# Reordering the first microseconds of a graph network: index load, bias split, layer norm and one-hots

### Which function is being tuned?

```python
edge_index = jnp.stack([src, dst])                       # 2048 edges, 128 nodes
h = jnp.maximum(_layernorm(x, axis=-1), 0.0)             # x: 128 x 768
x = x + _L0_gnn_ref(h, edge_index, edge_attr_256, ...)   # 3 message layers, then attention
h = jnp.maximum(_layernorm(x, axis=-1), 0.0)
x = x + _L1_gnn_ref(h, src, dst, ...)                    # graph attention, 12 heads

# in _L0_gnn_ref
nodes = node_features @ Wn.T + bn
edge_proj = edge_features @ We.T + be
for l in range(L):
    msgs = nodes[src] + nodes[dst] + edge_proj
    agg = jax.ops.segment_sum(msgs, dst, num_segments=n)
    combined = jnp.concatenate([nodes, agg], axis=-1)
    h = combined @ W1[l].T + b1[l]
    h = jax.nn.relu(_layernorm(h, ln_g[l], ln_b[l]))
    nodes = h @ W2[l].T + b2[l] + nodes
```

### Which lines change?

- The indices are issued first on ScalarE's queue and no longer first on SP's, so that SP's queue begins with the edges.
- The small tensors are issued by GpSimd once the second edge transfer has landed; before, ScalarE issued them at the start.
- GpSimd splits the biases; before, VectorE did it between the destination one-hots and the layer norm.
- VectorE writes four source one-hots ahead of the layer norm and twelve behind it; before, all 16 came behind it.
- The three memsets that complete `pick` move from the start of VectorE's program to behind the source one-hots, and `brow` is cleared before `pick`.
- ScalarE copies the destination one-hots to bf16 ahead of the square root for the layer norm of x, no longer behind it.

```diff
+SRC_FIRST = 4
...
-        bias_split = sem("bias_split")
+        bias_split, bias_step = sem("bias_split"), sem("bias_step")
...
@@ sync
-            sp.dma_start(idx_sb[:], idx).then_inc(in_idx, 16)
             for i in range(4):
...
@@ gpsimd
             nc.gpsimd.tensor_copy(identb[:], ident[:]).then_inc(identb_ready, 1)
+
+            pool.wait_ge(in_bias, 16)
+            nc.gpsimd.tensor_copy(bias_p[:, 0, :], bias_sb[:]).then_inc(bias_step, 1)
+            pool.wait_ge(bias_step, 1)
+            nc.gpsimd.tensor_tensor(bias_r[:, 0, :], bias_sb[:], bias_p[:, 0, :], ALU.subtract).then_inc(bias_step, 1)
+            pool.wait_ge(bias_step, 2)
+            nc.gpsimd.tensor_copy(bias_p[:, 1, :], bias_r[:, 0, :]).then_inc(bias_step, 1)
+            pool.wait_ge(bias_step, 3)
+            nc.gpsimd.tensor_tensor(bias_p[:, 2, :], bias_r[:, 0, :], bias_p[:, 1, :], ALU.subtract).then_inc(bias_split, 1)
+
+            pool.wait_ge(in_ef[1], 16)
+            pool.dma_start(small[:], small_in).then_inc(in_small, 16)
...
@@ scalar
+            act.dma_start(idx_sb[:], idx).then_inc(in_idx, 16)
             act.dma_start(bias_sb[:], biases).then_inc(in_bias, 16)
-            act.dma_start(small[:], small_in).then_inc(in_small, 16)
...
             act.wait_ge(onehot_f, 4)
+            nc.scalar.copy(oh_dstb[:], oh_dst[:]).then_inc(onehot_b, 1)
             std_of(0)
-            nc.scalar.copy(oh_dstb[:], oh_dst[:]).then_inc(onehot_b, 1)
...
@@ vector
+            V.memset(brow[:], 0.0).then_inc(brow_zero, 1)
             V.memset(pick[:], 0.0).then_inc(pick_ready, 1)
-            V.memset(brow[:], 0.0).then_inc(brow_zero, 1)
-            dve.wait_ge(pick_ready, 1)
-            for i in range(3):
-                V.memset(pick[32 * i:32 * i + 3, i, :], 1.0).then_inc(pick_ready, 1)
...
-            dve.wait_ge(in_bias, 16)
-            link(V.tensor_copy(bias_p[:, 0, :], bias_sb[:]))
-            link(V.tensor_tensor(bias_r[:, 0, :], bias_sb[:], bias_p[:, 0, :], ALU.subtract))
-            link(V.tensor_copy(bias_p[:, 1, :], bias_r[:, 0, :]))
-            V.tensor_tensor(bias_p[:, 2, :], bias_r[:, 0, :], bias_p[:, 1, :], ALU.subtract).then_inc(bias_split, 1)
+            def source_rows(js):
+
+                for j in js:
+                    ins = V.tensor_scalar(oh_srcb[:, j, :], iota[:], idxf[:, 0, j:j + 1], None, ALU.is_equal)
+                return ins
+
+            source_rows(range(0, SRC_FIRST))
...
             normalise(0, [x_sb[:, 0:HF], x_sb[:, HF:D]])
-            for j in range(ET):
-                ins = V.tensor_scalar(oh_srcb[:, j, :], iota[:], idxf[:, 0, j:j + 1], None, ALU.is_equal)
-            ins.then_inc(onehot_b, 1)
+            source_rows(range(SRC_FIRST, ET)).then_inc(onehot_b, 1)
+            dve.wait_ge(pick_ready, 1)
+            for i in range(3):
+                V.memset(pick[32 * i:32 * i + 3, i, :], 1.0).then_inc(pick_ready, 1)
```

### What does the profiler show before the change?

The page is one execution under the profiler, slowest core; times in us unless marked ns, Lnnn a source line. Parts: engine busy times, 40 slices in busy tenths (PEclk is TensorE's granted clock), DMA queues, the critical chain, the costliest instruction groups (busy, mean ns, idle before and its releaser), DMA issues.

```text
span 155.2 us, 2700 instructions
## 1 busy us (share of the span) xinstructions
PE 145.5 (94%) x1001; PEld 136.0 (88%) x1001; DVE 135.2 (87%) x243; ACT 107.2 (69%) x190; POOL 3.4 (2%) x15
## 2 busy tenths in 40 slices
PE   6989999999979999979999989999999999989970
PEld 6988999998959999959999977999999999869860
DVE  6987896999879999978999978999695997786794
ACT  3069614986596798769498759498697897457930
POOL 4000300000000000000000000000000000000000
PEclk9999999999999999999999999999999999999996
DMA  4999899999999999996878991284000000000001
GB/s 123 388 426 376 297 420 425 427 423 428 420 418 430 420 420 409 371 375 202 287 238 295 349 417 59 52 358 204 0 0 2 0 4 0 0 0 0 4 34 68
DMA packets 5858, 37.13 MB, mean 239 GB/s; under 512 B 1044, under 2 KB 1622, under 8 KB 2390
## 3 DMA queue, kind: packets, MB, share of 16 engines
q1 hardware_dynamic: 5625, 36.77, 60.0%
q10 hardware_dynamic: 221, 0.20, 0.4%
HBM read 36.52 MB, written 0.39 MB: 238 GB/s over the span
## 4 chain that ended last, share of the span: by engine, by line
PE 79%; DVE 17%; issue 2%; ACT 1%; DVEq 0%; ACTq 0%
PE bank L358 19%; PE bank L361 19%; PE bank L367 19%; DVE xhat L946 4%; PE bank L483 3%; DVE stats L936 2%; DVE shared L924 2%; PE bank L640 2%; PE bank L388 2%; PE bank L348 2%; PE bank L570 2%; PE bank L394 2%; DVE shared L955 2%; DVE ring L1197 2%; PE bank L405 1%
## 5 line engine op out<-in xcount | busy, mean ns | idle before, releaser
L991 DVE TENSOR_TENSOR w_lo<-ring,w_hi 128x1152 fp32r<-128x1152 f32 x52 | 68.9, 1352 | 2.2 <-ACT w_hi L750 2.1
L750 ACT CAST w_hi<-ring 128x1152 fp32r<-128x1152 f32 x52 | 58.8, 1159 | 8.5 <-PE bank L367 4.3
L358 PE MATMUL bank<-w_hi,aggT_hi 128*128 128x384 f32 x90 | 21.4, 345 | 0.0
L361 PE MATMUL bank<-w_lo,aggT_hi 128*128 128x384 f32 x90 | 20.7, 337 | 0.0
L367 PE MATMUL bank<-w_hi,aggT_lo 128*128 128x384 f32 x90 | 20.5, 342 | 0.0
L358 PE MATMUL bank<-w_hi,nodesT_hi 128*128 128x384 f32 x78 | 19.6, 358 | 0.1
L361 PE MATMUL bank<-w_lo,nodesT_hi 128*128 128x384 f32 x78 | 17.9, 337 | 0.0
L367 PE MATMUL bank<-w_hi,nodesT_lo 128*128 128x384 f32 x78 | 17.8, 336 | 0.0
L361 PEld LDWEIGHTS bank<-w_lo,aggT_hi 128*128 128x128 f32 x90 | 15.9, 188 | 0.4 <-DVE w_lo L991 0.4
L358 PEld LDWEIGHTS bank<-w_hi,aggT_hi 128*128 128x128 f32 x90 | 15.7, 188 | 0.6 <-ACT aggT_hi L716 0.5
L367 PEld LDWEIGHTS bank<-w_hi,aggT_lo 128*128 128x128 f32 x90 | 15.6, 188 | 0.1
(11 more groups left out here) (136 smaller groups left out, 205.2 us busy)
## 6 DMA issues: line engine op xcount, KB each, us to landing
ring<-wstream SPq DMA_DIRECT2D x26, 1152.0 KB, 9.9
ring<-wo SPq DMA_DIRECT2D x1, 2304.0 KB, 8.5
shared<-ef SPq DMA_DIRECT2D x4, 512.0 KB, 6.5
we_sb<-we SPq DMA_DIRECT2D x1, 768.0 KB, 5.0
x_sb<-x SPq DMA_DIRECT2D x1, 384.0 KB, 5.3
out<-ring SPq DMA_DIRECT2D x3, 128.0 KB, 1.7
small<-small_in ACTq DMA_DIRECT2D x1, 161.0 KB, 4.6
brow<-bias_p SPq DMA_DIRECT2D x6, 6.0 KB
```

The source lines that it names most:

```text
L358: pe.matmul(bank[:, 0:HF], his[i], w_hi[:, js, i, :], start=start and i == 0, stop=False)
L361: pe.matmul(bank[:, 0:HF], his[i], w_lo[:, js, i, :], start=False, stop=False)
L750: nc.scalar.copy(w_hi[:, j % JSLOTS, :, :], ring[:, g % SLOTS, part * JU:(part + 1) * JU, :]).then_inc(hi_ready, 1)
L991: V.tensor_tensor(w_lo[:, j % JSLOTS, :, :], ring[:, g % SLOTS, part * JU:(part + 1) * JU, :], w_hi[:, j % JSLOTS, :, :].bitcast(F32), ALU ...
```

### How long did it take before?

| | before |
|---|---|
| time, median of 3 runs | 157.0 us |
| profiled execution | 157.02 us |
| its span | 155.2 us |
| TensorE busy | 145.5 us (94%) |
| VectorE busy | 135.2 us (87%) |
| ScalarE busy | 107.2 us (69%) |
| GpSimd busy | 3.4 us (2%) |
| chain of waits | TensorE 79%, VectorE 17%, issue 2%, ScalarE 1% |
| warm-up matmuls | 1.26 to 5.98 us |
| indices, from issue to landing | 1.9 us |
| small tensors (161 KB), from issue to landing | 4.6 us |

### What did the forecast say?

TensorE was taken to bound the kernel after its warm-up matmuls; winning its waits of 0.41 and 0.27 us gives at most 0.68 us, likely not all. Predicted 156.4 us, 8 in 10 between 156.15 and 156.75.

### Faster or slower?

Change in run time: +0.35%.

The change makes the kernel slower: 157.72 us (median of 4 runs, 157.49 to 157.78) against 157.01 us for the kernel before in the same job; the ratio from the runs is 1.0035, with a 95% interval of 1.0022 to 1.0049 (the two medians alone give 1.0045). The profiled execution took 157.78 us, its span is 155.9 us, 0.7 us more than before.

A forecast was written before the change was run, and what follows sets the result against it.

The forecast's parts named there:

- TensorE bounds the kernel and finishes earlier only by what it starts earlier before 16.16 us: From the node projection's first matmul at 16.16 us to a layer's first layer norm, the chain lies on TensorE without a gap.
- two waits, 0.41 us for edges and 0.27 us for one-hots, can be won: Opening stretch: TensorE waits for the second edge transfer and VectorE's last source one-hots; both should go, 0.68 us in sum.
- the normalised x will be there about 1.0 us earlier: Ahead of the layer norm VectorE loses 1.03 us bias split and 0.66 us memsets, gains 0.67 us source one-hots; TensorE needs 0.41.
- at worst GpSimd slows the one-hots or the indices land late behind edge packets: Opening stretch: x normalised over 1.2 us later than counted, transposes wait longer, about 157.4 us; slower had chance 0.05.
- GpSimd's split may slow the one-hots: Opening stretch: GpSimd's bias split runs beside VectorE's destination one-hots and slows them; part of the way to about 157.4 us.
- the small tensors no longer travel ahead of the edges: Opening transfers: 161 KB leave the edges' way and edges issue about 0.4 us earlier, so the 0.41 us edge wait goes.

### Why was the prediction wrong?

The forecast was 156.4 us, faster; measured were 157.72 us, slower. **The main cause is that the change sends transfers of the opening stretch by other queues, and two of these moves each cost more than the whole gain in order.** The new order alone, all transfers as before, took the kernel from 157.15 to 156.69 us, a gain of 0.46 us. The indices on ScalarE's queue land 3.7 us after their issue and not 1.9: this alone, made in the kernel before, took it from 157.12 to 158.42 us. In the changed kernel's trace the late indices head the chain and end as a 1.64 us wait of TensorE. The small tensors on GpSimd's queue are a second cause of like size, which shows only when the first is taken away: with the indices put back alone the kernel took 158.12 us, and with indices and small tensors put back 156.94 us.

- **That TensorE bounds the kernel and finishes earlier only by what it starts earlier before 16.16 us: right.** The node projection started 0.67 us later, and the span ended 0.7 us later.
- **That two waits, 0.41 us for edges and 0.27 us for one-hots, can be won: right as a list of waits.** Both are gone in the changed kernel. With the new order alone the ratio to the kernel before was 0.998 (0.9964 to 0.9996), and in its trace a 0.40 us wait for the normalised x takes their place.
- **That the normalised x will be there about 1.0 us earlier, since VectorE loses the bias split and three memsets: wrong, and this is the step that failed.** It was 1.12 us later (10.84 against 9.72 us). The sum took the indices to be there when VectorE asks for them, as before, though the change sends them by another queue, and so counted the three memsets as 0.66 us won. Measured: the one-hots start 1.14 us later (4.67 against 3.53), they take 0.42 us longer (3.65 against 3.23), four source one-hots add 0.65, the bias split takes 1.03 away; 1.14 + 0.42 + 0.65 - 1.03 = 1.18 us, of which 0.06 come back at the square root. The late start is the largest term.
- **That at worst GpSimd slows the one-hots or the indices land late behind edge packets, x comes over 1.2 us later than counted and the kernel takes about 157.4 us: the right mechanism, given too little weight.** Both happened. The normalised x came 2.1 us later than counted (10.84 us, where 9.72 - 1.0 = 8.7 was counted), but "slower" had a chance of only 0.05.
- **Why the indices are late.** They leave at 0.74 us on ScalarE's queue, in the same moment as 512 KB of edges on SP's. With SP silent until they had landed, the same transfer on the same queue took 1.8 us. Ahead of the edges on SP's queue they took 1.9 to 2.0. The packet records show how: with SP silent their 128 pieces went from 1.74 to 2.26 us; in the changed kernel they went from 2.54 to 3.89 us, and 83 edge pieces of 4 KB began in that time. The Trainium skill, "DMA: Bandwidth & Descriptors", section on queues, rings and completion order, says that the two queues feed rings on the same 16 engines, which turn between them packet by packet. The traces agree in that pieces of both queues went in turns, and another queue was no way past what was under way: 1.8 us more for 16 KB.
- **That GpSimd's split may slow the one-hots: named as a danger, and it did, but it is the smaller part.** Two one-hots beside GpSimd's two subtractions took 507 and 446 ns and not 282; those beside its two casts took 273 to 308. With the split held back behind them, the 16 took 3.22 us and not 3.65, and the time stayed at 157.85 us. The Trainium skill, "SBUF — State Buffer", section on the two sides, says that VectorE and GpSimd share a pair of ports which one of them holds for a whole instruction, if VectorE's operation runs in a two-port mode or reads two inputs from SBUF. The two stretched one-hots agree with such a lock, those beside the casts show none, and no run here shows in which mode the one-hots ran.
- **That the small tensors no longer travel ahead of the edges: the term with the wrong sign.** The forecast took 161 KB out of the edges' way and gave no price to where they went. In two pairs of kernels that differ in this transfer alone, GpSimd's queue cost 158.12 - 156.94 = 1.18 us and, with the split on VectorE, 158.18 - 156.69 = 1.49 us. In the traces of the second pair the node projection's first row starts at the same time, 15.50 and 15.46 us; 1.3 of the 1.6 us between the two are lost right behind it, where the bias matmul starts at 19.81 us against 18.51, after a wait of 1.12 us for bias rows that the partner doesn't have.
- **How GpSimd's queue does this stays open.** The small tensors then travel among edges and weights, but the partner moved the same bytes, only earlier. Between 4 and 8 us the DMA engines of the slower kernel of the second pair were about as busy as its partner's (1.01 and 1.05) and moved 351 GB/s against 417, though the small tensors were issued only at 8.21 us, so they can't have slowed that stretch with their own bytes. Nor need the change be what slowed it: two runs of one kernel, with the indices put back alone, moved 421 GB/s there (157.19 us) and 379 (158.03 us). These are single traces. The cost is shown by the times, its mechanism is not.
- **The two costs don't add.** Indices put back alone recovered nothing in the median: 158.12 us (157.19 to 158.37) is not below 157.72. In a run of that kernel at 158.03 us TensorE no longer waits for x, but 1.23 us for edges and 0.34 us for bias rows. How late indices would do with the small tensors back and the rest of the change kept was not tried.
- **The split on GpSimd would have won little anyway.** With indices and small tensors put back, it brought the node projection's first row to 14.93 us against 15.46 with the split on VectorE, but the bias matmul ran at 18.69 against 18.51: it waited 0.55 us for the bias rows. The medians are 156.94 and 156.69 us. With the small tensors still on GpSimd's queue, sending the rows earlier, ahead of the second weight group, took such a wait away and put one of 0.85 us for edges in its place (157.95 us).

### What carries over to other kernels?

A small transfer that starts a chain was best placed here first on the queue that carries the bulk; on another queue it competed with everything issued at the same moment, for 1.8 us. Holding the bulk back until it had landed made it quick too, but that kernel took 158.66 us. When a change moves work and transfers together, price the move of each transfer as an item of the sum, with its new landing time. And where the transfers of a stretch run back to back, an engine made earlier meets the next landing: look for that landing before counting the gain.

### What did the runs show of the hardware that was not expected?

- 16 KB took 1.8 us with SP's queue silent, 1.9 to 2.0 us ahead of bulk on the same queue, and 3.7 to 4.0 us on another queue beside bulk.
- A 161 KB transfer moved from ScalarE's queue to GpSimd's cost 1.18 and 1.49 us in two pairs of kernels, though it was wanted only at 17 to 18 us and no engine waited for it; it landed 5.3 to 7.3 us after its issue, against 3.9 to 6.3.
- When the nine bias rows ((24 + 24 + 18) x 3 = 198 pieces of 256 bytes) went ahead of the second weight group, the DMA engines moved 165 GB/s at a DMA share of 0.88 in those two microseconds, where edges and weights move about 425 GB/s at 1.00 to 1.02. The rows' own pieces took little of it: by the packet records 3.8 of 28.1 us of engine time. The 23 weight pieces of 9216 bytes took 19.5 us, 0.85 us each and not 0.35 as in other busy stretches. Why they were slow there is not shown.
